# One buffer less, a fifth block of exponentials, two-mask ternary weights and new orders in a transformer layer

### What does this kernel compute?

```python
def quantize(w):                       # w1, w2: (704, 256); w3: (256, 704)
    gamma = mean(abs(w))
    return clip(round(w / (gamma + 1e-8)), -1, 1)

h  = layernorm(x)
q, k, v = h @ Wq + bq, h @ Wk + bk, h @ Wv + bv      # 16, 4, 4 heads of 16
q, k = rope(q).astype(bf16), rope(k).astype(bf16)
a  = softmax(where(causal, q @ k.T, -inf)) * 256 ** -0.5
x1 = x + layernorm((a @ v) @ Wo + bo)
f  = layernorm(x1)
g  = sigmoid(f @ quantize(w1).T) * (f @ quantize(w2).T)
out = x1 + layernorm(g @ quantize(w3).T)
```

### What does the change do?

- The residual input x_res and the sum x1 share one buffer; the load of x for a batch waits for the last output of the batch before instead of for its x1.
- The ring of exponentials has 5 blocks instead of 4.
- The ternary weights are no longer one tile (w > t) - (w < -t) made by VectorE. VectorE writes two masks of 0 and 1, and TensorE turns both, one against the identity and one against its negative, summing in PSUM in f32. The second masks lie in xT (two) and in the free part of o_both.
- All step lists but GpSimd's for the start are new. Of those of the batches only two lines are shown here.

```diff
-RING = 4
+RING = 5
 TENSOR_START = ordered((
-    "EEPEPEPEPEPEPEPPoKmmmmmmmmmmmmmWWmmmmmmmmmmmmmmmmmmmmmmmWWWWq"), START_STEPS)
+    "EEPEPEPEPoEPEPEPPKWWWmmmmmmmmmmmmmmmmmmmmmmmmmmmmmmmmmmWmmWWq"), START_STEPS)
 TENSOR_WHOLE = ordered((
-    "ssssmsmssmmsmsssmssmvmmQmmvmssmmsssmssmmvvmmssvmmmsstmmsssmmvsmsmmsssmmvmmsssmmvssmmsssvsmssmssqvssm"
+    "sssmsssmmssmmsssmssmvssmQmmmssvmmssmsmsmsvvmmmvsmmmssstmssmmvmssmmmsssmvmmsssmmvmmsmssvssmmsssqsvsms"
...
 SCALAR_START = ordered((
-    "EEEEPPEEEEPPPPKWWWWWWq"), START_STEPS, SCALAR_STEPS)
+    "EEPEEPPEEEPEPPKWWWWWWq"), START_STEPS, SCALAR_STEPS)
...
 VECTOR_START = ordered((
-    "PPRRPPRRPPRRPoPRRzzzmmmmmmmmmmmmmmmmmmmmmmmmmmmmmmmmmmmmi"), START_STEPS)
+    "PPRRPPRRoPPRRPPRRzzzmmmmmmmmmmmmmmmmmmmmmmmmmmmmmmmmmmmmi"), START_STEPS)
...
+        nidenth = sb("nidenth", [P, P], F16)
...
-        x1 = sb("x1", [P, NT, D])
+        x1 = x_res
...
+        rest = o_both[:].rearrange("p a b -> p (a b)").bitcast(F16)[:, 3 * HT * D:4 * HT * D]
+        q_low = [xT[:].rearrange("p a n -> p (a n)")[:, i * HT * D:(i + 1) * HT * D] for i in range(2)] + [rest]
...
-                sp.wait_ge(x1_ready, FROM + b * NT)
+                sp.wait_ge(out_ready, FROM + b * NT)
                 sp.dma_start(x_res[:], of_batch(x_d, b)).then_inc(res_loaded, 16)
...
             def turn_weights(b, n):                      # TensorE
                 i, k = divmod(n, KT)
-                pe.wait_ge(w_q, i + 1)
-                pe.wait_ge(w_thr, 2)
+                pe.wait_ge(w_high, i + 1)
+                pe.wait_ge(w_low, i + 1)
                 if n >= 2:
                     pe.wait_ge(wt_ready, n - 1)
                 for ht in range(HT):
-                    if i < 2:
-                        src = q16[:, i, :].rearrange("p (h d) -> p h d", d=D)[:, ht, k * P:(k + 1) * P]
-                    else:
-                        src = q16[:, i, :].rearrange("p (k h) -> p k h", k=KT)[:, k, ht * P:(ht + 1) * P]
-                    mm = nc.tensor.transpose(psF[:, n % 2, :].bitcast(F16)[:, ht * P:(ht + 1) * P], src, identh[:])
+                    dst = psF[:, 2 * (n % 2) + ht // 3, ht % 3 * P:ht % 3 * P + P]
+                    for q, eye, first in ((q16[:, i, :], identh, True), (q_low[i], nidenth, False)):
+                        if i < 2:
+                            src = q.rearrange("p (h d) -> p h d", d=D)[:, ht, k * P:(k + 1) * P]
+                        else:
+                            src = q.rearrange("p (k h) -> p k h", k=KT)[:, k, ht * P:(ht + 1) * P]
+                        mm = nc.tensor.matmul(dst, src, eye[:], start=first, stop=not first)
                 mm.then_inc(wt_mm, 1)
...
             def turn_weights(b, n):                      # ScalarE
-                src = psF[:, n % 2, :].bitcast(F16)[:, 0:HT * P]
+                src = psF[:, 2 * (n % 2):2 * (n % 2) + 2, 0:HT * P // 2]
...
             def quantise(b, i):                          # VectorE
-                nc.vector.tensor_scalar(q16[:, i, :], raw[:, i, :], thr[:, i, 1:2], None,
-                                        ALU.is_lt).then_inc(w_low, 1)
-                dve.wait_ge(w_low, i + 1)
-                nc.vector.scalar_tensor_tensor(out=q16[:, i, :], in0=raw[:, i, :], scalar=thr[:, i, 0:1],
-                                               in1=q16[:, i, :], op0=ALU.is_gt,
-                                               op1=ALU.subtract).then_inc(w_q, 1)
+                nc.vector.tensor_scalar(q16[:, i, :], raw[:, i, :], thr[:, i, 0:1], None,
+                                        ALU.is_gt).then_inc(w_high, 1)
+                nc.vector.tensor_scalar(q_low[i], raw[:, i, :], thr[:, i, 1:2], None, ALU.is_lt).then_inc(w_low, 1)
...
+            diag(nidenth[:], -1.0, ALU.not_equal, more_consts)
```

More of the change, by code:

```diff
@@ L129 @@
 TENSOR_START = ordered((
-    "EEPEPEPEPEPEPEPPoKmmmmmmmmmmmmmWWmmmmmmmmmmmmmmmmmmmmmmmWWWWq"), START_STEPS)
+    "EEPEPEPEPoEPEPEPPKWWWmmmmmmmmmmmmmmmmmmmmmmmmmmmmmmmmmmWmmWWq"), START_STEPS)
 TENSOR_FIRST = ordered((
-    "msmsssmmsmsssmsmsmvssmmQmmsvsmmsssmsssmvvmmmvssmmmstsmsmmsssmvsmmssmmsvsssmmmssvmmssmssvssmmmssqmssv"
-    "sssmmmvvsssmmmsssmvsmssmmstssmmsssmsvvvmsmssQsmsmmvsmssmmtsmvsssmmmvmmsssmmssmmssmsssmsmmsssvvqsssvv"
-    "mssmmssmmvssmmssstmmsssvssvsssmmsssmvvsssmmmbmsssvsbmmmstmsssmmvmmsmsmsssmsmmsvmsssmmmsssvsEvsEPsssv"
@@ L135 @@
-    "EqvvPEPsEPsssEPssEPssEssPssPsssvssvvvssstKtsssbvwsMMsswMssswsMMwsMsssvvsssTsMMsssvvssssMMTsssTvvvMTM"
-    "tMGbMOMwMMwGwOMMwGOGOGOTGOTMMTTMMGOGOGMdMMdMOGOMGMOGMMOMdMMdMMddNdd"), FIRST_STEPS)
-TENSOR_WHOLE = ordered((
-    "ssssmsmssmmsmsssmssmvmmQmmvmssmmsssmssmmvvmmssvmmmsstmmsssmmvsmsmmsssmmvmmsssmmvssmmsssvsmssmssqvssm"
[L139 to L142, removed]
@@ L143 @@
-TENSOR_LAST = ordered((
[L144 to L148, removed]
+    "Qmmsssmmmsssmmssmssmvsssmmmvvssmmsssmssmmmssvmmssmvvmmsssmmssmtssmmssmmmssmvssmmmvmsssmssmmssvqsssmv"
@@ new lines @@
+    "vmmsssmmssmsmvsmmsssmvsssmmmssvtmsssmmsssQmmssmvvssmmmvvmssmmssmmsstmmsssvmsssmmmssvvsssmmsssqvssmms"
+    "ssmssmssmmvvmmstsssmvmmsssvssmmsssmmsmssvvssbvsmmssbmsssmmmsstmmsssmvssmmmssvmmmssvsssmmmssvvEsvsssE"
+    "PEqvPsssEPEPsEPsEPssEsPsssPsssvsssvsssvvtKtsssbvwssMMswMssswswsMssssMMssvsMsMsssssTsvvvvMsssTMMTvvTt"
+    "MMGbMOMwMMwwGwOGOMMGOGOGTTOTTMMGOGOGMMdMMdOGMOMMGOMMGOMMdMdMMMddNdd"), FIRST_STEPS)
+TENSOR_WHOLE = ordered((
+    "sssmsssmmssmmsssmssmvssmQmmmssvmmssmsmsmsvvmmmvsmmmssstmssmmvmssmmmsssmvmmsssmmvmmsmssvssmmsssqsvsms"
+    "smmsssmmvvsssmmmsstmssvssmmmsssvssmmsssmmQvvmmmsssmvmsmsmssmtsssmmmssvsmmmssvssmmmsssmsvvsssmmqssvvs"
+    "smmssmmsssmvsmmsstsmsmmssvvssmmssbssmvvmsssmmbmsssmmtmsssmmvsmmssmmssvmmsmssmvsmmsmsssvEsssvsssEPssq"
+    "vvvEPEPssEPEsssPssEPsEssPsssPssstsssvvvvKtsssbvwMwMMsswssMsMwsssvMsssvsssvsssMssTMMsssssTssvvvTMvMTt"
+    "MMGbMOMwMwMMwGOwGOGOGTOGTMMTOTMMGOGMMOGOMMddMMGMOMGOMGOMdMMdMMddNdd"), STEPS)
@@ L150 @@
+TENSOR_LAST = ordered((
+    "sssmmsssssmmsQsssmmmvmsssmmsssmmvvvmmssmssmmvmssmmmsssmmtssmmsvmmmsssmvsmmsssmmvmsssmmmsssvvmsssqmss"
+    "mmmsssmmsvvsmsmmssvmssstmssmmssvsmsssmmvvmssmmsmsQsvmmmsssvsmssmmmssstmmmsssvmsssmmsmssvvsssmmmsssqv"
+    "vvsmsmsmsstmssmsmmsssvsssmmmsssmssmsvvvmmmsssmvmssmsbsmmsssmmvmssmmssmmvmmssmssmbmssmtsssvvsssqssvss"
+    "sssvvsssvssstsssssvvvsstssbswssswssswsssvsswssvssTvvsTsssssTsssvsssvTvvGtOGbOwGwOGOwwGOGTOTTTGOdGOGd"
+    "dOGOGOGOddddd"), STEPS)
 SCALAR_START = ordered((
-    "EEEEPPEEEEPPPPKWWWWWWq"), START_STEPS, SCALAR_STEPS)
+    "EEPEEPPEEEPEPPKWWWWWWq"), START_STEPS, SCALAR_STEPS)
@@ L152 @@
 SCALAR_FIRST = ordered((
-    "ssssssssssssssssssssvQsssssssssssssssssssssssssqssssssssvssssssssssssssssvssQsssssssssssssssssssssqs"
-    "ssssssvssssssssssssssssvsssbsssbssssssssssssssssEsssEssssqEEEsssEsEssssEvsssssssssvsssKbssssssssssss"
-    "ssssTssssssssTssssTvTgbgpgpgpTTggTTpppggppggpgppgpN"), FIRST_STEPS, SCALAR_STEPS)
+    "QssssssssssssssssssssssvssssssssssssssssssssssqssssssssssvssssssssssssssssvssQssssssssssssssssssssqs"
+    "ssssssssvsssssssssssssssvssbsssbssssssssssssssssssssEsssEEqssEsEEssEvssEsssssssssssssvKssbssssssssss"
@@ L156 @@
+    "sssssssssssTsssssTTvTgbgpgpggTpTTgTppgpggpppgpggppN"), FIRST_STEPS, SCALAR_STEPS)
 SCALAR_WHOLE = ordered((
-    "sssssssssssssQsssssssvsssssssssssssssssssssssssqsssssssvsssssssssssssssvssssQssssssssssssssssssssssq"
-    "ssssssvssssssssssssssssvssssbsbssssssssssssssssssssEssEssqEEssEEsssvEssssEsssssssssssvKbssssssssssss"
-    "ssssssssTssssTssssTvTbgpggpgTTTpgTppggpgppgpgpggppN"), STEPS, SCALAR_STEPS)
+    "ssssssssssssssQssssssssvsssssssssssssssssssssssqssssssvsssssssssssssssssvQssssssssssssssssssssssssss"
@@ L160 @@
+    "qsssssssvsssssssssssbssvsssbsssssssssssssssssssEsssEsssssqEEvssEEsssssEsEsssssssssssvKsbssssssssssss"
+    "ssssssssTsssssTsssTvTgbpggpggTgTTppTppgggpppgpggppN"), STEPS, SCALAR_STEPS)
 SCALAR_LAST = ordered((
-    "ssssssQssssssssssssssssvsssssssssssssssssssssssqssssssssvssssssssssssssssssvsssQssssssssssssssssssss"
-    "ssqvssssssssssssssssssssvsssssssssssssssssbbssssssssssqssssssvssssssssssssvsssbssssssssssssssTsssTss"
-    "sssTssssssTvggbppgpgggTTTpTppgpggpgppggpp"), STEPS, SCALAR_STEPS)
+    "ssssssssssssssssssvssssQssssssssssssssssssssssssqssssssvsssssssssssssssssvssQsssssssssssssssssssssss"
@@ L165 @@
+    "ssqvssssssssssssssssssssvsssssssssssssbsssssbssssssssqsssssssvsssssssssssvssssbssssssssssssssssTsTss"
+    "sssTssssssTvggbppgpggTTgpTTppgggppgppggpp"), STEPS, SCALAR_STEPS)
 VECTOR_START = ordered((
-    "PPRRPPRRPPRRPoPRRzzzmmmmmmmmmmmmmmmmmmmmmmmmmmmmmmmmmmmmi"), START_STEPS)
+    "PPRRPPRRoPPRRPPRRzzzmmmmmmmmmmmmmmmmmmmmmmmmmmmmmmmmmmmmi"), START_STEPS)
 VECTOR_FIRST = ordered((
-    "mmmmmmmmmmmmmmmmmmmmmmmtmmmmmnmmAAmmmmmmimmmmmmmAAmmmmmmmtnmmmmBmmmmmmAmmAAmmmmmmmtmmminmAmmBmmmmmmt"
@@ L169 @@
-    "mmmCCmCmmnmmmCmmmmmmmmmmmmmmmmmmtCnCCiPRPRCPRPPRRPPRRPRtntnwyMMZwMryZwyMaZxrXMMrwcyaaZxMMXxrXalxccXl"
-    "MclMMltnMMMgMwyMZMwyraZwyxrXZwagxyrMaZggcrxXXalxcXcMlMclMlggMMgMMMgdMdDDggffMMgMMMgdDMMdfDMMfdDIdDff"
```

(41 more changed lines are left out.)

### Where does the old version spend its time?

How to read it: one execution, slowest core, us unless ns; L and a number is a source line. 1 busy time by engine, 2 the same in 40 slices (tenths; PEclk the granted TensorE clock), 3 DMA queues, 4 the chain that set the end, 5 groups by cost and what they waited for, 6 DMA issues and landing times.

```text
span 793.2 us, 14084 instructions
## 1 busy us (share of the span) xinstructions
PE 728.7 (92%) x4678; PEld 336.3 (42%) x4678; DVE 643.9 (81%) x1389; ACT 476.2 (60%) x1030; POOL 252.9 (32%) x441
## 2 busy tenths in 40 slices
PE   4578999999988999999998999999999999999975
PEld 2324334454545343354445333455345433334434
DVE  5997998877978989886897999986898897755654
ACT  4606778666343687757443777867442678777431
POOL 3001113213357022121467221131466311213456
PEclk9899999999999999999999999999999999999989
DMA  6140000001001300001001300001000200000001
GB/s 218 26 134 1 1 1 2 1 5 38 14 1 55 107 1 1 1 1 42 14 2 41 120 1 2 1 2 41 14 1 28 80 1 2 1 1 1 1 6 48
DMA packets 19687, 20.95 MB, mean 26 GB/s; under 512 B 2720, under 2 KB 17312, under 8 KB 19616
## 3 DMA queue, kind: packets, MB, share of 16 engines
q1 hardware_dynamic: 19616, 20.06, 8.4%
HBM read 11.67 MB, written 4.19 MB: 20 GB/s over the span
## 4 chain that ended last, share of the span: by engine, by line
PE 78%; DVE 8%; ACT 6%; issue 4%; POOL 3%; DMA 1%; SPq 1%; POOLq 0%; DVEq 0%; ACTq 0%
PE psF L567 18%; PE psF L544 15%; PE psA L523 14%; PE psF L622 8%; PE psA L459 5%; PE psX L593 4%; DVE pmax L876 3%; PE psA L526 3%; PE psX L643 3%; ACT probs L730 2%; PE psX L577 2%; PE psA L643 2%; PE psX L465 1%; PE psX L586 1%; PE psA L607 1%
## 5 line engine op out<-in xcount | busy, mean ns | idle before, releaser
L876 DVE TENSOR_REDUCE pmax<-psA 128x4 f32<-128x512 f32 x576 | 365.3, 682 | 40.2 <-PE psA L523 28.9
L730 ACT ACTIVATE probs<-psF 128x512 f32<-128x512 f32 (+3 forms) x768 | 326.0, 498 | 108.2 <-PE psF L544 102.8
L523 PE MATMUL psA<-kpad,qta 128*128 128x512 bf16 x576 | 195.2, 384 | 10.8 <-DVE pmax L876 5.7
L1077 POOL TENSOR_SCALAR_AFFINE_SELECT probs<-probs 128x512 f32<-128x512 f32 x128 | 84.2, 658 | 362.4 <-ACT probs L730 356.5
L544 PE MATMUL psF<-qtb,kpad 128*128 128x512 bf16 (+3 forms) x768 | 194.1, 328 | 4.8 <-ACT probs L730 3.6
L544 PEld LDWEIGHTS psF<-qtb,kpad 128*128 128x128 bf16 x768 | 68.9, 97 | 134.4 <-ACT probs L730 85.4
L567 PE MATMUL psF<-probs,vones 128*32 128x512 f32 (+3 forms) x1152 | 116.2, 495 | 0.5 <-ACT oT L740 0.2
L523 PEld LDWEIGHTS psA<-kpad,qta 128*128 128x128 bf16 x576 | 54.2, 97 | 95.4 <-DVE pmax L876 61.8
L1094 POOL TENSOR_TENSOR probs<-gt,probs 128x512 f16<-128x512 f32 x48 | 55.3, 1156 | 46.4 <-ACT probs L767 46.0
L1046 POOL TENSOR_TENSOR rt<-ve,neghalf 128x1 f32<-128x1 f32 (+1 forms) x104 | 62.0, 596 | 8.7
L1044 POOL TENSOR_SCALAR ve<-mv 128x1 f32<-128x1 f32 (+1 forms) x104 | 20.9, 201 | 118.2 <-DVE mv L924 68.4
(11 more groups left out here) (96 smaller groups left out, 743.0 us busy)
## 6 DMA issues: line engine op xcount, KB each, us to landing
x_pre<-in_L_attn_x SPq DMA_DIRECT2D x8, 512.0 KB, 4.5
kpad<-ktall SPq DMA_DIRECT2D x64, 64.0 KB, 2.0
x_res<-in_L_attn_x SPq DMA_DIRECT2D x4, 1024.0 KB, 7.0
out<-outb SPq DMA_DIRECT2D x32, 128.0 KB, 1.7
probs<-in_L_ffn_w SPq DMA_DIRECT2D x2, 640.0 KB, 6.7
probs<-in_L_ffn_w SPq DMA_DIRECT2D x1, 704.0 KB, 8.9
wqkv<-in_L_attn_Wq SPq DMA_DIRECT2D x1, 256.0 KB, 5.0
wo<-in_L_attn_Wo SPq DMA_DIRECT2D x1, 256.0 KB, 6.8
```

The lines of the kernel that those rows point to most:

```text
L523: mm = nc.tensor.matmul(psA[:, bank, :], qta[:, g % 2, qi * P:(qi + 1) * P], kpad[:, g, :, j * P:(j + 1) * P], start=True, stop=(j < qi))
L730: nc.scalar.activation(probs[:, Q % RING, h, 0:n], psF[:, U % S_BANKS, 0:n], ACT.Exp).then_inc(exp_done, 1)
L876: nc.vector.tensor_reduce(pmax[:, qi, :, j], psA[:, max_bank(g, u, banks)[0], :].rearrange("p (h k) -> p h k", h=GH), AX.X, ALU.max).then_ ...
L1077: nc.gpsimd.affine_select(out=v, in_=v, compare_op=ALU.is_ge, fill=0.0, base=0, pattern=[[0, GH], [1, P]], channel_multiplier=-1).then_inc ...
```

### What were the times without the change?

| | before |
|---|---|
| median of 3 runs | 794.43 us (793.62 to 795.75) |
| the profiled execution, its own time | 795.0 us |
| its span in the profile | 793.2 us |
| TensorE matmuls (PE) busy | 728.7 us, 92% |
| TensorE weight loads (PEld) busy | 336.3 us, 42% |
| VectorE (DVE) busy | 643.9 us, 81% |
| ScalarE (ACT) busy | 476.2 us, 60% |
| GpSimd (POOL) busy | 252.9 us, 32% |
| mean granted TensorE clock | 0.985 |

### Faster or slower?

Change in run time: -0.43%.

| | before | changed |
|---|---|---|
| median of 7 runs each, side by side | 795.53 us (793.38 to 795.86) | 791.41 us (790.75 to 792.05) |
| ratio, with its 95% interval | 1 | 0.9957 (0.9943 to 0.9971) |
| span of the profiled execution | 793.2 us | 789.3 us |
| VectorE busy | 643.9 us | 638.3 us |
| ScalarE busy | 476.2 us | 475.9 us |

The kernel is 4.1 us faster by the medians, 3.4 us by the ratio (0.43% of 795 us, interval 0.29% to 0.57%).

A forecast was written before the change was run, and what follows sets the result against it. TensorE was taken to bound the kernel after the first 65 us. From 794.4 us, 5 us for the batches and 1 us for the start came off, giving 788.4 us; predicted 788.5 us, range 779 to 797 us.

The forecast's parts named there:

- TensorE bounds the batches: After the first 65 us TensorE is busy 99.5 of 100 us between 250 and 350 us, stalls included; new orders may close waits.
- The fifth block hardly helps: Ring of exponentials: of ScalarE's 108.2 us idle before them, 102.8 us waited for score matmuls, hardly anything for a free block.
- values could therefore run later: Batches: with a fifth block, values run behind exponentials long finished, so part of TensorE's 24.8 us wait before values goes.
- Sharing x1 with x costs nothing: Load of x moves behind the previous batch's last output, still well ahead of its reader: no effect on time.
- about 1.3 us a batch: Batches: an estimated 5 us back in all, out of 146 us of waits of TensorE's load queue.
- I count the start as 1 us gained.: Start: gains from masks and earlier weight turns, set against later keys, were counted as 1 us gained.
- The cost was foreseen as 1 to 2 us: Start: ScalarE's absolute sums among the x turns block on the raw weights, so keys may come 1 to 2 us later.
- The two gains set against it: Start: VectorE's cheaper masks, at most about 1 us showing of 2.4 us, and weight turns moved forward, about 1 us.
- The earlier weight turns: Start: two of the four weight turns behind the last maximum move forward, gaining about 1 us.
- The doubled turns: Start: TensorE's weight turns double, but their matmuls take only some 0.07 us each.

### Why was the prediction wrong in size: the start?

The main cause of the result is the new order of the last batch. In the old kernel, with the ring left at four blocks, the four new lists of that batch alone brought the time from 794.5 to 790.34 us (ratio 0.9951, interval 0.9934 to 0.9967), as much as the whole change (0.9957); in the changed kernel, with the old lists of that batch, the gain was gone (1.0002). The other parts nearly cancel: the first batch's lists bring some (with the old ones put back the change was worth 0.9977 instead of 0.9957, with overlapping intervals), the start takes about 1.2 us, the rest nothing.

The prediction expected 788.4 us from 794.4 us: 5 us from the batches, 1 us from the start. Measured were 791.41 us from 795.53 us. Point by point:

- TensorE bounds the batches, and its busy time holds waits that another order can close. This held: no instruction of the batches became faster, yet the first batch became 2.75 us shorter and the last 2.56 us. In the last batch 2.24 us of it lie in the attention, which ran at a granted clock of 1.00 in both kernels, and are order alone; in the first some 1.1 us of it is a fall of the clock that the changed kernel does not have, and 1.7 us is order.
- The fifth block hardly helps, since exponentials do not wait for a free block. This held: the old lists with a ring of five and the shared buffer gave 0.9996 (0.9981 to 1.0011). The thought that values could therefore run later did not: the winning order of the last batch works with four blocks.
- Sharing x1 with x costs nothing. This held in the same run, within its interval.
- "about 1.3 us a batch", 5 us in all. By the marks the sum was 5.1 us (2.75 - 0.18 - 0.01 + 2.56), but that is luck in part: the two middle batches gained nothing, and about 1.1 us of the first batch's gain is the clock, which the prediction did not count. The orders gave about 4 us.
- "I count the start as 1 us gained." This is the step that failed. By the same marks the start lost 1.22 us (first queries with maxima at 65.25 us instead of 64.03 us), a miss of 2.2 us, more than half of the 3.9 us by which the span shrank. Other traces bear the sign out: 63.14 to 64.79 us in four with the old start, 65.20 to 65.97 us in three with the new one. The cost was foreseen as 1 to 2 us and came as 2.16 us: ScalarE waited 5.75 us for the raw weights, TensorE 3.67 us for ScalarE, and its projections ran at a granted clock of 0.50 (18 to 24 us), so the keys came at 34.89 instead of 32.73 us and the first maximum 2.08 us late. (The keys spread too: 32.69 to 34.34 us in the four traces of the old start, 34.89 to 35.49 us in the three of the new one.) The two gains set against it did not come. VectorE's masks saved 2.8 us (8.4 to 5.6 us, forecast as 2.4 us), and none of it showed, as the first maximum had to wait for a matmul. The earlier weight turns seem to give back 0.84 us (from the last reduction of the maxima to the queries 2.26 us instead of 3.10 us), but the kernel before ran that stretch at a granted clock of 0.75, and three other traces of its start at 0.96 to 1.00 took 2.25 or 2.26 us.
- The doubled turns were called cheap, some 0.07 us a matmul. Behind the maxima they are not: with the old lists of the start kept and the two masks in place, it took 4.31 us from the last reduction to the queries, against 3.10 us with one tile per weight at a like clock. The new order of the start leaves two of the four turns there.

The Trainium skill, in "VectorE: DVE Perf Modes", section "Mode 2×_2P — use both read ports for one tensor", says that an operation with one tensor and a scalar can stream that tensor through both read ports, and one with two tensors cannot. The trace agrees in direction: 1.02 us for one f32 source, 1.82 us where the f16 mask is read beside it.

What in the last order closes the waits is not settled. Counted in the written lists of TensorE, it has 32 runs of value steps instead of 37. A run's ends do cost TensorE time: in the old kernel's timeline one full value step holds it 1.00 us until the next matmul begins (667.33 to 668.33 us), two in one run 1.85 us (670.11 to 671.96 us):

```profile
667.33 1.06 PE L567 MATMUL psF<-probs,vones 128*32 128x512 f32 x8
668.33 0.39 PE L523 MATMUL psA<-kpad,qta 128*128 128x512 bf16 x1
...
670.11 1.92 PE L567 MATMUL psF<-probs,vones 128*32 128x512 f32 x16
671.96 0.50 PE L544 MATMUL psF<-qtb,kpad 128*128 128x384 bf16 x2
```

That is 0.15 us a run, an estimated 0.8 us for five, of the 3.05 us. It cannot be the whole: the new TensorE list alone, with the same 32 runs, made the kernel 0.78% slower; and the middle batches' list has 34 runs instead of 37 and brought nothing, while the first batch's has 34 in both kernels and gained. The waits of TensorE's load queue fell 4.1 us in that stretch with all four lists (40.2 to 36.1 us) and not with TensorE's alone (40.1 us).

### What carries over to other kernels?

When orders are chosen anew, mark each stage by one instruction that begins it and compare the marks: here 16 us fewer waits of TensorE's load queue came out as 4 us, and the marks said at once that two of four batches had not moved. Credit the enabling change (the fifth block, the saved buffer) only after it ran alone and the new order ran without it. And lists of several engines are one schedule: TensorE's new list of the last batch with the other engines' old ones cost 6.8 us (801.29 against 794.5 us). And before a fall of the clock is called free because two kernels with and without it take equal time, look for a second fall elsewhere in the stretch.

### What did the runs show of the hardware?

One fall of TensorE's clock costs a batch 1.1 to 1.4 us. In the kernel before, TensorE was busy 0.83 of the 2 us from 220 us on, then the granted clock fell (0.50 from 224 to 226 us, that is 1.2 of 2.4 GHz), and four feed-forward matmuls took 1.89 us instead of 1.03 us. Every trace with the old lists of the first batch has one such fall in it, at one of two places; the three with the new lists have none. Times in us, with VectorE's first projected output, y, as the mark in the middle:

| kernel | fall in the first batch | copy of queries to y | y to the next copy |
|---|---|---|---|
| before | 222 to 228 us | 117.46 | 67.69 |
| before, last batch's new TensorE list | 222 to 228 us | 117.44 | 67.74 |
| before, ring of five and shared x1 | 65 to 70 us | 118.82 | 66.53 |
| before, last batch's four new lists | 65 to 70 us | 118.82 | 66.54 |
| changed, first batch's old lists | 65 to 70 us | 118.56 | 66.52 |
| changed | none | 115.77 | 66.63 |
| changed, start's old lists | none | 115.75 | 66.62 |
| changed, last batch's old lists | none | 115.77 | 66.62 |

With the same lists the part that holds the fall is longer, ahead of y by 1.1 to 1.4 us and behind it by 1.1 to 1.2 us. Why the new lists have no fall is not shown.

In "TensorE: Matmul & The Clock Gate", section "HAM oscillation — how this bites in real kernels", the Trainium skill tells that idling between groups of matmuls sends the clock back to its slow level. The trace agrees that the fall follows idling. Idling alone does not decide it here: the changed kernel was busy 0.93 and 0.82 of the 2 us from 218 and from 220 us on, and its granted clock stayed at 1.00.
